# The second linear layer's weights multiplied with the feed-forward's ahead of the chunks, in an attention block on one core

### Which function is being tuned?

```python
x = x + attn(cond(x, ids_a), Wqkv, Wo)           # cond: base + routed low-rank part
x1 = x
# cond2: base, bias and one own adapter per sample, rank 16, slot ids_b[sample]
y = x1 @ W2.T + b2 + 2.0 * ((x1 @ A_s) @ B_s)
# ffn: 8 gates, a threshold, 8 experts of rank 16
gate = softmax(y @ W_gate.T)
thr = sigmoid(y @ W_thr + b_thr) * 0.125
w = relu(gate - thr); w = w / sum(w)
h = y @ A_w.T                                    # 8 x 16 rows
out = x1 + y @ W_base.T + b_base + 2.0 * ((h * w) @ B_w)
```

### What was edited?

Ahead of the chunks the kernel forms the product of `W2` (and of all eight samples' `B_s`) with `U`, the 1168 columns made of `W_base`, `A_w` and the gates, in three column spans of 512, 384 and 272. The results go to HBM (`formed`, `formed_b`), the gates' part to SBUF, and the bias products are summed by VectorE. `cond2` and `ffn` become one stage, `second`, that reads x1 instead of y. W2's tiles are loaded once for each span.

```diff
-TILES = {"pre": 16, "body": 10, "post": 24}
+TILES = {"pre": 16, "body": 10, "post": 14}
+SPANS = ((0, 512), (512, 384), (896, 2 * P + GATES))
+UC = 8 * P + P + GATES
+STORES = 4
...
 # SyncE
+            for j in range(RING):
+                load_forming(j)
+                load_u(0, j)
             sp.wait_ge(slots_ready, 1)
             for b in range(SAMPLES):
                 a = sp.value_load(slot_ids[0:1, b:b + 1], min_val=0, max_val=SLOTS - 1)
                 sp.dma_start(gathered_a[b // CS, :, :, b % CS, :],
                              adapters_a[bass.ds(a, 1)].rearrange("s p k r -> p (s k) r")
                              ).then_inc(adapters_ready, 16)
-                sp.dma_start(gathered_b[b // CS, :, b % CS], adapters_b[bass.ds(a, 1)].to_broadcast([3, R, D])
+                sp.dma_start(gathered_b[:, b, :], adapters_b[bass.ds(a, 1)].rearrange("s p n -> p (s n)")
                              ).then_inc(adapters_ready, 16)
+                if b < KT - RING:
+                    load_u(0, RING + b)
+            for n in range(RING, KT):
+                load_forming(n)
+            load_forming(ADAPTERS_TILE)
+            for m in range(KT, 3 * KT):
+                load_forming(ring_tile(m))
+                load_u(m // KT, m % KT)
+                if 0 <= m - KT - 4 < ROW_TILES:
+                    load_row(m - KT - 4)
...
 # TensorE
-            def cond2(sec):
+            def second(sec):
...
                 last.then_inc(o_ready, 1)
-                base_and_lora(sec, 16, 6, 5, hid_src, 1, own_lora, 4, {})
-
-            def ffn(sec):
                 pe.wait_ge(o_read, sec.value("o_read", 4))
-                linear(sec, ob[:, 1, :], 14, y1, ready=lambda kt: pe.wait_ge(mm_read, sec.value("mm_read", 16 + kt + 1))
-                       ).then_inc(o_ready, 1)
+                linear(sec, ob[:, 1, :], 4, hid_src, stop=False)
+                pe.wait_ge(hg_lo, sec.value("hg_lo", 1))
+                pe.wait_ge(own_lo, sec.c * 2 + 2)
+                own_lora(ob[:, 1, :], U_A, P, True).then_inc(o_ready, 1)
                 pe.wait_ge(s_read, sec.value("s_read", 0))
-                logits(sec, 1, sc[:, 0, :], y1)
-                base_and_lora(sec, 24, 16, 15, y1, 2, lora, 6, {(0, 4): lambda: turn_logits(sec, 1, 6),
-                                                                (2, 0): lambda: turn_gates(sec, 7)})
+                logits(sec, 1, sc[:, 0, :], hid_src)
+                base_and_lora(sec, 16, 6, 5, hid_src, 2, both_loras, 6, {(0, 4): lambda: turn_logits(sec, 1, 6),
+                                                                         (2, 0): lambda: turn_gates(sec, 7)})
+
+            def form(c):
+                cols = SPANS[c][1]
+                for j in range(KT):
+                    n = ring_tile(KT * c + j)
+                    pe.wait_ge(w_lo[n % RING], n // RING + 2)
+                    pe.wait_ge(u_lo, KT * c + j + 1)
+                    for k in range(KT):
+                        if j == 0 and c:
+                            pe.wait_ge(form_read, (KT + 1) * (c - 1) + (k + 2 if k < KT - 1 else KT + 1))
+                        last = product(form_bank(c, k), column(n % RING, 0, k), column(n % RING, 1, k),
+                                       hid[:, 0, j, 0:cols], hid[:, 1, j, 0:cols], j == 0, j == KT - 1)
...
+                pe.wait_ge(form_read, (KT + 1) * c + 1)
+                for j in range(KT):
+                    last = product(form_bank(c, KT), lora_b[:, 0, j * P:(j + 1) * P], lora_b[:, 1, j * P:(j + 1) * P],
+                                   hid[:, 0, j, 0:cols], hid[:, 1, j, 0:cols], j == 0, j == KT - 1)
+                    last.then_inc(u_used if j < KT - 1 else form_ready, 1)
+
+            for c in range(3):
+                form(c)
+            pe.wait_ge(form_read, 3 * (KT + 1))
             with pe.Fori(0, CHUNKS) as c:
...
 # ScalarE
+            def store_formed(c, k):
+                e = (KT + 1) * c + k
+                c0, cols = SPANS[c]
+                bank = form_bank(c, k)
+                act.wait_ge(form_ready, e + 1)
+                if e >= STORES:
+                    act.wait_ge(form_stored[e % STORES], 16 * (e // STORES))
+                to = on_way[e % STORES]
...
+                copy = nc.scalar.copy(to[:, 0:cols], bank).then_inc(form_out, 1)
...
+            for m in range(3 * KT):
+                c, j = m // KT, m % KT
+                if m == 5:
+                    adapters_hi()
+                if m + 3 < 3 * KT:
+                    forming_hi(m + 3)
+                if j + 3 < KT:
+                    write_u_hi(c, j + 3)
+                if m == KT:
+                    stage_x(0)
+                if KT + 4 <= m < 2 * KT + 4:
+                    write_x_hi(0, m - KT - 4)
+                if j == KT - 1:
+                    for k in range(KT):
+                        store_formed(c, k)
+                    if c < 2:
+                        for n in range(3):
+                            write_u_hi(c + 1, n)
+                    store_formed(c, KT)
```

More of the change, by code:

```diff
@@ L57, with base_column, ring_tile @@
 AHEAD = (0, 1, 2, 3, 5, 6)
-GATHER_AT = 90
-assert TILES_CHUNK % RING == 0 and TILES["body"] % RING == 0 and GATHER_AT % RING == 0
+FORMED_AT = 90
+assert TILES_CHUNK % RING == 0 and TILES["body"] % RING == 0 and FORMED_AT % RING == 0
+GATES = 16
+SPANS = ((0, 512), (512, 384), (896, 2 * P + GATES))
+UC = 8 * P + P + GATES
+U_GATES, U_A = 896, UC - P
+ROW_TILES = KT + 2
+FORMING = 25
+FORM_ROUNDS = FORMING // RING
+ADAPTERS_TILE = KT
+STORES = 4
+def base_column(i):
+    return i * P if i < KT - 1 else U_GATES + GATES
+def ring_tile(m):
+    return m + (m >= KT)
 COUNTS = {
-    "mm_ready":   (14, 14, 32, 1),
-    "mm_hi":      (8, 0, 8, 0),
-    "mm_read":    (14, 14, 32, 2),
+    "mm_ready":   (14, 14, 24, 1),
+    "mm_hi":      (8, 0, 0, 0),
+    "mm_read":    (14, 14, 24, 2),
     "s_ready":    (10, 8, 1, 0),
@@ L134, in round @@
         before = {"pre": 0, "body": TILES["pre"], "post": TILES["pre"] + BODIES * TILES["body"]}[self.kind]
-        turns = (before + tile) // RING + 1
+        turns = FORM_ROUNDS + (before + tile) // RING + 1
         per_chunk, per_body = TILES_CHUNK // RING, TILES["body"] // RING
@@ L152, in build, with in_wide @@
         gathered_a = nc.dram_tensor("gathered_a", (CHUNKS, P, KT, CS, R), F32, kind="Internal").ap()
-        gathered_b = nc.dram_tensor("gathered_b", (CHUNKS, 3, CS, R, D), F32, kind="Internal").ap()
+        gathered_b = nc.dram_tensor("gathered_b", (P, SAMPLES, KT * R), F32, kind="Internal").ap()
+        formed = nc.dram_tensor("formed", (KT + 1, P, D), F32, kind="Internal").ap()
+        formed_b = nc.dram_tensor("formed_b", (CHUNKS, OWN, UC), F32, kind="Internal").ap()
         hid = sb("hid", [P, 2, KT, CHUNK], F32R)
-        wide = sb("wide", [P, 4, HG, CHUNK], F32R)
+        wide_base = (nc.sbuf_base + 63) // 64 * 64
+        ctx.enter_context(nc.sbuf_tensor("wide_room", [P, 4 * HG * CHUNK], F32))
+        def in_wide(name, offset, shape, dt=F32):
+            return nc.alloc_sbuf_tensor_at(name, shape, dt, offset=wide_base + offset)
+        QUARTER = HG * CHUNK * 4
+        wide = in_wide("wide", 0, [P, 4, HG, CHUNK], F32R)
+        own_b = in_wide("own_b", 0, [3 * OWN, UC], F32R)
+        own_b_raw = in_wide("own_b_raw", QUARTER, [3 * OWN, UC])
+        own_a_raw = in_wide("own_a_raw", QUARTER + 4800, [P, KT, OWN])
+        own_a = in_wide("own_a", QUARTER + 4800 + KT * OWN * 4, [P, KT, 2, OWN], F32R)
+        own_h = in_wide("own_h", 2 * QUARTER, [3 * OWN, CHUNK], F32R)
+        on_way = [in_wide(f"on_way{n}", n * CHUNK * 4 if n < 3 else 2 * QUARTER, [P, CHUNK]) for n in range(STORES)]
+        u_row = in_wide("u_row", 2 * QUARTER + CHUNK * 4, [P, D])
         acc = sb("acc", [P, KT, CHUNK])
@@ L267, in build @@
         setup = semaphore("setup")
+        u_raw = [semaphore(f"u_raw{j}") for j in range(KT)]
+        u_hi = semaphore("u_hi")
+        u_lo = semaphore("u_lo")
+        u_used = semaphore("u_used")
+        form_used = semaphore("form_used")
+        form_ready = semaphore("form_ready")
+        form_out = semaphore("form_out")
+        form_read = semaphore("form_read")
+        gates_hi = semaphore("gates_hi")
+        form_stored = [semaphore(f"form_stored{n}") for n in range(STORES)]
+        row_loaded = semaphore("row_loaded")
+        row_done = semaphore("row_done")
+        b2_loaded = semaphore("b2_loaded")
+        own_loaded = semaphore("own_loaded")
+        own_hi = semaphore("own_hi")
+        own_lo = semaphore("own_lo")
         passed = semaphore("passed")
@@ L311, in o_t, with form_bank, wait_used @@
             return wide[:, 2 + hl, h, :]
[L313 to L318, removed]
+        def form_bank(c, k):
+            banks = (mm[:, 0, :], mm[:, 1, :], ob[:, 0, :], ob[:, 1, :], ptb1[:], ptb[:], sc[:, 0, :], sc[:, 1, :])
+            return banks[(k + c) % KT][:, 0:SPANS[c][1]]
+        def wait_used(engine, m):
```

(257 more changed lines are left out.)

69 lines of the change are left out of this document (31 added, 38 removed).

### What does the profiler show before the change?

The page is one execution under the profiler, slowest core; times in us unless marked ns, Lnnn a source line. Parts: engine busy times, 40 slices in busy tenths (PEclk is TensorE's granted clock), DMA queues, the critical chain, the costliest instruction groups (busy, mean ns, idle before and its releaser), DMA issues.

```text
span 2868.6 us, 42104 instructions
## 1 busy us (share of the span) xinstructions
PE 2826.9 (99%) x13792; PEld 2366.1 (82%) x13792; DVE 1688.1 (59%) x3395; ACT 1246.6 (43%) x2498; POOL 506.1 (18%) x676
## 2 busy tenths in 40 slices
PE   6999999999999999999999999999999999999999
PEld 4888888888888888888888888888888888888887
DVE  4566666664456666666445666666544666666654
ACT  2444444442244444444225444444422544444532
POOL 0222222210022222221002222222000322222200
PEclk8999999999999999999999999999999999999999
DMA  6222222223312222222332222222323122222232
GB/s 210 74 81 76 77 80 80 78 84 130 143 67 80 80 80 77 84 75 98 125 130 73 79 76 85 82 80 73 118 96 141 67 83 85 80 80 73 70 113 96
DMA packets 83936, 262.71 MB, mean 92 GB/s; under 512 B 17000, under 2 KB 17512, under 8 KB 83304
## 3 DMA queue, kind: packets, MB, share of 16 engines
q1 hardware_dynamic: 72896, 234.21, 23.4%
q10 hardware_dynamic: 10944, 27.27, 2.7%
HBM read 253.06 MB, written 10.49 MB: 92 GB/s over the span
## 4 chain that ended last, share of the span: by engine, by line
PE 69%; issue 27%; POOL 2%; DVE 1%; ACT 1%; ACTq 0%; POOLq 0%; DVEq 0%
PE mm L390 19%; PE mm L391 19%; PE mm L392 19%; PE ptb L493 3%; PE ob L390 2%; PE ob L392 2%; PE ob L391 2%; POOL turn L901 2%; PE sc L396 1%; PE sc L397 1%; PE ptb L511 0%; DVE probs L984 0%; ACT probs L698 0%; PE ptb L391 0%; PE ptb L392 0%
## 5 line engine op out<-in xcount | busy, mean ns | idle before, releaser
L390 PE MATMUL mm<-hid,w_sb 128*128 128x512 f32 x1728 | 689.2, 399 | 0.0
L392 PE MATMUL mm<-hid,w_sb 128*128 128x512 f32 x1728 | 674.9, 391 | 0.0
L391 PE MATMUL mm<-hid,w_sb 128*128 128x512 f32 x1728 | 673.6, 390 | 0.0
L923 DVE TENSOR_TENSOR w_sb<-w_raw_sb,w_sb 128x1024 fp32r<-128x1024 f32 x427 | 545.4, 1281 | 66.5 <-ACT w_sb L662 66.0
L662 ACT CAST w_sb<-w_raw_sb 128x1024 fp32r<-128x1024 f32 x427 | 446.8, 1051 | 262.5 <-PE mm L392 208.7
L390 PE MATMUL mm<-wide,w_sb 128*128 128x512 f32 (+1 forms) x1464 | 549.4, 375 | 0.0
L901 POOL TENSOR_TENSOR turn<-turn,swap 128x512 f32<-128x512 f32 x160 | 276.4, 1727 | 1533.3 <-DVE swap L931 1533.3
L391 PE MATMUL mm<-wide,w_sb 128*128 128x512 f32 (+1 forms) x1464 | 545.4, 373 | 0.0
L392 PE MATMUL mm<-wide,w_sb 128*128 128x512 f32 (+1 forms) x1464 | 543.0, 371 | 0.0
L392 PEld LDWEIGHTS mm<-hid,w_sb 128*128 128x128 f32 x1728 | 324.3, 188 | 70.3
L391 PEld LDWEIGHTS mm<-hid,w_sb 128*128 128x128 f32 x1728 | 325.2, 188 | 63.3
(11 more groups left out here) (247 smaller groups left out, 3366.0 us busy)
## 6 DMA issues: line engine op xcount, KB each, us to landing
w_raw_sb<-stream SPq DMA_DIRECT2D x437, 512.0 KB, 3.2
acc<-x ACTq DMA_DIRECT2D x4, 2048.0 KB, 8.5
out<-acc ACTq DMA_DIRECT2D x32, 256.0 KB, 2.4
probs<-x ACTq DMA_DIRECT2D x15, 256.0 KB, 5.0
swap<-x ACTq DMA_DIRECT2D x10, 256.0 KB, 3.4
turn<-x ACTq DMA_DIRECT2D x10, 256.0 KB, 4.8
w_raw_sb<-gathered_b SPq DMA_DIRECT2D x4, 384.0 KB, 3.3
v_raw<-x ACTq DMA_DIRECT2D x5, 256.0 KB, 4.9
```

The source lines that it names most:

```text
L390: nc.tensor.matmul(bank, w_hi_ap, x_hi_ap, start=start, stop=False, skip_group_check=True)
L391: nc.tensor.matmul(bank, w_hi_ap, x_lo_ap, start=False, stop=False, skip_group_check=True)
L392: return nc.tensor.matmul(bank, w_lo_ap, x_hi_ap, start=False, stop=stop, skip_group_check=True)
L923: nc.vector.tensor_tensor(lo, w_raw_sb[:, s, :], f(hi), ALU.subtract).then_inc(w_lo[s], 1)
```

### How fast was the old version?

| what | value |
|---|---|
| time, median of 3 runs | 2869.34 us (2868.76 to 2869.76) |
| span of the profiled execution | 2868.6 us |
| PE busy | 2826.9 us (99%), 13792 matmuls |
| VectorE busy | 1688.1 us (59%) |
| ScalarE busy | 1246.6 us (43%) |
| GpSimd busy | 506.1 us (18%) |
| DMA | 262.71 MB, mean 92 GB/s; 210 GB/s in the first 72 us |
| granted TensorE clock, mean | 0.996 |

### What happened to the run time?

New time over old: 0.9819, so faster.

The kernel after takes 2817.31 us (2816.27 to 2818.05) against 2869.32 us (2868.76 to 2869.76): a ratio of 0.9819, 95% interval 0.9805 to 0.9833, so 52 us less. The profiled execution is 2815.2 us against 2868.6 us, 53.4 us less.

The account below looks back on a forecast made before the run. The prediction took TensorE to bound the kernel everywhere but at the start, busy 99% of the span. Matmuls -59 us, the old wait -14 and new stops +38 gave -35 us: 2834 us, from 2806 to 2858.

Parts of the forecast that it names:

- chunks: Per chunk, cond2's base of 192 matmuls goes and two own-adapter matmuls come: 4 x 190 x 0.228 = 173 us off TensorE.
- forming's matmuls: Ahead of the chunks, 216 matmuls in each of three spans, at 0.228, 0.173 and 0.127 us: 114 us added once.
- the stop in the old first chunk: In the first cond, TensorE's 13.9 us wait for tiles queued behind the gathers should go, with forming ahead: -14 us.
- new stops of forming, with the lower clock: At the start, W2-tile wait 7 us, late-span transfers 12, bank emptying and cond's tile splitting 15, lower clock 4: +38 us.
- nothing would be lost in the chunks: In the chunks, the own adapter's short chain hides behind the 24 matmuls of the first factor: no loss.
- I allow 12 us: Last two spans: some 22 MB in about 65 us, 340 GB/s, against 210 on average at the old start; 12 us allowed.
- Perhaps 7 us: In forming, TensorE wants the sixth W2 tile near 40 to 45 us, but the gathers precede it: perhaps 7 us standing.
- 15 us: Emptying eight banks through four staging buffers at three span ends, and splitting cond's first tile after them: 15 us.
- 4 us: After forming's stops at the span ends, TensorE runs at a lower clock: 4 us.
- The way by which the time could have ended above before: Transfer-bound forming takes 200 us, not 150; each chunk waits 6 us for its adapters: near 2900 us; chance of slower 0.08.

### Why was the prediction right, and which of its terms were not?

The forecast was 2834 us, with a range of 2806 to 2858; 2817.3 us was measured. Direction and mechanism held; the stops of forming were taken too large and those of the old start too small.

The main cause is that TensorE, busy nearly all the time, has less to do. Each chunk lost 41.7 us (707.7 to 666.0), 167 us in four; the products formed once cost 114 us of matmuls. With 192 matmuls put back into each chunk and nothing else, the kernel took 2989.6 us, 172.3 more: 0.224 us for each, 0.226 by the distance between chunks. To within 1.2 us a chunk, what the removed stage had cost were its matmuls, and not its tile loads or the way of y through the other engines.

Term by term, in us, between the two profiled executions (2868.6 and 2815.2):

| term | forecast | measured |
|---|---|---|
| chunks | -173 | -166.7 |
| forming's matmuls | +114 | +113.6 |
| the stop in the old first chunk | -14 | -18.0 |
| the launch's start and x | not counted | -5.3 |
| new stops of forming, with the lower clock | +38 | +23.0 |
| sum | -35 | -53.4 |

The misses did not cancel out: apart from the chunks' 6 us, every one that matters made the kernel faster than the forecast.

The 5.3 us: before, the first gate matmul started at 20.8 us, after 9.2 us of start, 24 matmuls (5.5) and 6.1 us that are waits for x (3.0) and starts up to 0.43 us apart. Now the start takes 7.8 us and the slow first matmuls cost 2.2, and x is there long before cond begins.

- That nothing would be lost in the chunks missed by a little: about 1 us a chunk is lost where VectorE adds a projection of the last attention group; it splits the own adapter's second part just ahead of that, for 1.4 us.
- "I allow 12 us" for 22 MB of transfers in the last two spans was the step furthest off: TensorE waited 2.5 us there, for a bank that ScalarE emptied late because it had waited for a W2 tile. The forecast had measured them by the average of the old start, 210 GB/s. Stretches within these spans moved 231 to 395 GB/s with TensorE busy 5.00 of 5.00 us.
- "Perhaps 7 us" for the sixth W2 tile behind the gathers was 1.0 us: each of the eight samples' pair of gathers now took 2 to 5 us of the queue, and they were out at 31 us, not 43. The second gather of each pair now writes runs of 512 bytes once instead of three copies; that this made the difference is not shown by a run of its own.
- "15 us" for emptying the banks and splitting cond's first tile held: 0.4, 7.3 and 5.1 us at the three span ends. With seven staging buffers instead of four the kernel took 2811.7 us, 5.6 less: the 7.3 us became 3.0, since ScalarE had waited 4.5 us for a store to land before it could split the next columns.
- "4 us" for a lower clock after such stops was too little; it was some 6. The first gate matmul starts at 152.1 us. Start (7.8), forming's matmuls (113.6), 24 matmuls of cond (5.5) and the waits (0.4, 1.0, 2.5, 7.3 and 5.1, together 16.3) make 143.2. Of the other 8.9 us 2.2 are the slow first matmuls of the launch, and some 6 lie behind the stops, in stretches whose granted clock was 0.54 to 0.91.
- That TensorE's old wait of 13.9 us, for tiles queued behind the gathers, should go was right, and it was worth 18.0 us, in part since TensorE also ran slowly behind it (granted clock 0.50 from 55 to 60 us). With only the gathers moved behind the first 20 weight tiles, the old kernel took 2852.2 us, 16.9 less. This third of the gain needs no product. That the other 5.3 us of the start fell because the start is shorter and x was loaded and split when cond began is read from the traces; no run isolates it.

The way by which the time could have ended above before, forming bound by its transfers and 6 us lost a chunk, did not come about: forming took some 139 us with its stops, and a chunk lost 1.2 us.

The starts of matmuls lie 228 ns apart for 512 columns and 125 ns for 272 here. The Trainium skill's page "TensorE: Matmul & The Clock Gate", in "Back-to-back issue gap", gives an isolated gap of N / 2.4 + 2.5 ns at full clock, which is 216 ns for 512 columns. By that formula I estimate 116 ns for 272. Both lie below what is measured; the measured spacing decides, and the sums above use it.

### What carries over to other kernels?

Where one engine is full, count its instructions, take their price from the distance between two starts, and the sum holds: 0.228 us read before, 0.226 us when the matmuls were put back. But ask what else a reordering repairs on the way: here 17 of 52 us came from a queue of gathers ahead of the first weight tiles, which can be moved without any product formed. Price work put in front of the loops by its matmuls and its seams, where banks are emptied, stores land and the clock is regained (23 us here); inside its stretches TensorE was as busy as in the loops.

### What was not expected of the hardware?

- The nine stores around the end of the second span, most of 192 KB, took 1.9 to 8.1 us to land (median 4.2), with a DMA share of up to 1.02: ScalarE's 4.5 us wait for a staging buffer was for the one that took 8.1 us.
- With 272 columns the weight loads fill all of a stretch (5.00 of 5.00 us), and still the starts lie 0.125 us apart, in step with the columns (0.173 us for 384): a full weight-load row did not mean that the loads had become the limit.
- After the 7.3 us stop of TensorE at the end of the second span the granted clock of the next 5 us was 0.54, close to the lower of its two levels (1.2 of 2.4 GHz). Starts of the 272-column matmuls lay 0.226 us apart there, from 110.15 to 114.59 us, before they were at 0.125 again: the stop cost some 2 us more than its length.
